# Layer 1's attention in two passes over pairs of heads on 64-row tiles, and full 32-row slots in the last layer's attention

## The chip, the cores and the metric

The kernel runs on one core of a Trainium2 chip. The metric is the device time of one execution, in microseconds (us). TensorE (PE) multiplies, VectorE (DVE), ScalarE (ACT) and GpSimd (POOL) work elementwise, SyncE (SP) issues transfers. All operands are f32 unless said otherwise; an f32 matmul stands in the trace as two MATMUL records (two halves), a bf16 one as a single record.

## The reference

A decoder of four layers on x (4 batches, 1024 rows, width 256) and a context (4, 77, 256). Each layer adds a gated attention and a gated feed-forward. The change is in two attentions.

Layer 1's attention (16 heads of width 64) takes its queries from the normed x and its keys and values from the 77 context rows followed by the 1024 rows of x, 1101 keys in all:

```
q, k, v = (heads(q) * scale, heads(k), heads(v))
sim = jnp.einsum('bhid,bhjd->bhij', q, k)
sim = jnp.where(mask_full[:, None, None, :], sim, max_neg)   # masks context keys only
attn = jax.nn.softmax(sim.astype(jnp.float32), axis=-1).astype(sim.dtype)
out = jnp.einsum('bhij,bhjd->bhid', attn, v)
out = out.transpose(0, 2, 1, 3).reshape(b, m, INNER) @ Wout
return layernorm(out, ln_o_g, ln_o_b)
```

Layer 3's first attention is causal self-attention with 16 heads of width 16 over the same 1024 rows; softmax, values and an output projection as above.

## The kernel before

The layers are stages, one after another, each with its own buffers, ended by a barrier. Within a stage every engine runs a list written by hand, and semaphores order them.

**Layer 1 (`long_attention`, tag L1a).** 32 passes (4 batches times 8 pairs of heads). A pass projects q, k and v of one pair into `qT`, `kT`, `V`; `qT` holds each head padded with 64 rows of zeros, so that one head's scores contract over all 128 rows. Then 16 units (2 heads times 8 tiles of 128 query rows) run in a pipeline. A unit on PE: nine transposes of the unit's exponentials (L1263), the context scores and the mask row of a later unit (L1246, L1247), its 1024 other scores (L1236), and the nine value products of the earlier unit (L1280). DVE takes the row maximum of 1101 scores (L1374), copies half of the transposes (L1439) and scales the output (L1382); ACT does the exponentials with their row sum (L1462) and the other copies (L1517). After eight pairs the outputs of a batch are transposed and projected into `y` (L1354, L1360).

**Layer 3 (`causal_attention`, tag L3a).** It already works in two passes over 16 groups of four heads, each head in a slot of 32 partitions of which it uses 16 (keys and queries, 17 with the row that carries the maximum) or 17 columns (values and the row sum). Pass one (`row_maxima`, L2165) computes scores with queries on partitions so that DVE can take row maxima (`largest`, L2245, L2248); pass two (`scores`, L2134) computes them with keys on partitions, four heads side by side in the array, ACT takes exponentials of the whole tile (L2345), and `values` (L2150) multiplies them without a transpose. Pass one of group n+1 runs between the steps of pass two of group n. All small jobs (`produce`/`consume`: projections Q, K, V, transposed maxima N, outputs) share one PSUM tile `i_ps` and are issued in the fixed order of `item`.

## Time and profile before

| what | value |
|---|---|
| median of 3 runs | 10966.92 us (10953.26 to 10976.17) |
| the profiled execution's own time | 10996.3 us |
| its span | 10994.5 us |
| PE busy over the span | 8499.6 us, 77% |
| DVE, ACT, POOL busy | 5009.6, 3276.3, 3055.2 us |
| mean granted TensorE clock | 0.843 of 2.4 GHz |

Times in the trace are microseconds from the start of the span. Busy shares are averages over stages with quite different limits, so each stage is read by itself. Granted clock 1.00 is 2.4 GHz and 0.50 is 1.2 GHz; values between are means over a stretch.

### The profile page before, as it was taken

How to read it: one execution, taken by the hardware profiler on the slowest of the kernel's cores; microseconds unless marked ns; L12 is line 12 of the kernel's file. 1: busy time of each engine (PE TensorE's matmuls, PEld its weight loads, DVE VectorE, ACT ScalarE, POOL GpSimd, SP SyncE). 2: the span in 40 equal slices, each digit the busy share in tenths (PEclk: the TensorE clock that was granted, in tenths of full speed). 3: DMA queues.
4: the chain of work that ended last, by engine and by line, in shares of the span. 5: the costliest groups of instructions: out<-in, count | busy, mean ns of one | idle time of the engine just before them, and what ended most of it. 6: DMA issues, size and time to landing. Idle time of an engine off the chain costs nothing. (4 is left out here: it accounts for less than half of the span.)

```text
span 10994.5 us, 125668 instructions
## 1 busy us (share of the span) xinstructions
PE 8499.6 (77%) x40906; PEld 5899.4 (54%) x40906; DVE 5009.6 (46%) x17102; ACT 3276.3 (30%) x7367; POOL 3055.2 (28%) x3121
## 2 busy tenths in 40 slices
PE   7855555555559999999999993966666779998894
PEld 4534444444437777777777772545555533333462
DVE  4644444444434333333333346354444545443457
ACT  2222222222223333333333332123323312222124
POOL 0067777777750000000000001026666610000000
PEclk9967777777769999999999996968888867776797
DMA  2067777777750000000000001138988810000100
GB/s 69 10 174 203 204 203 203 202 204 203 203 163 5 4 3 4 4 3 4 4 3 4 3 3 71 49 67 178 174 177 179 188 38 1 1 1 7 35 0 27
DMA packets 311881, 900.90 MB, mean 82 GB/s; under 512 B 53683, under 2 KB 110647, under 8 KB 309188
## 3 DMA queue, kind: packets, MB, share of 16 engines
q0 software_dynamic: 245760, 805.50, 29.0%
q1 hardware_dynamic: 65108, 81.79, 2.3%
q10 hardware_dynamic: 720, 10.49, 0.2%
q8 instruction: 88, 1.44, 0.1%
q14 instruction: 205, 1.67, 0.1%
HBM read 883.29 MB, written 14.29 MB: 82 GB/s over the span
## 5 line engine op out<-in xcount | busy, mean ns | idle before, releaser
L949 PE MATMUL L0e_o_ps<-L0e_ring,L0e_diag 128*128 128x256 f32 x4096 | 1414.7, 520 | 1101.8 <-ACT L0e_diag L897 1101.8
L738 POOL DMA_INDIRECT L0e_ring<-in_L_table,L0e_idx x2048 | 2022.4, 988 | 647.9 <-issue 607.4
L949 PEld LDWEIGHTS L0e_o_ps<-L0e_ring,L0e_diag 128*128 128x128 f32 x4096 | 1090.0, 272 | 1435.2 <-ACT L0e_diag L897 1142.0
L836 DVE CUSTOM_DVE_ANT_0 L0e_ring<-L0e_ring,L0e_hn 128x256 f32<-128x256 f32 x2048 | 731.2, 421 | 1335.4 <-DMA L0e_ring<-in_L_table,L0e_idx 1330.7
L1280 PEld LDWEIGHTS L1a_misc_ps<-L1a_V,L1a_PT 128*128 128x128 f32 (+1 forms) x9216 | 1126.0, 195 | 263.9 <-issue 214.3
L1280 PE MATMUL L1a_misc_ps<-L1a_V,L1a_PT 128*128 128x64 f32 (+1 forms) x9216 | 1111.5, 276 | 38.6 <-ACT L1a_PT L1517 38.6
L738 POOL DMA_INDIRECT L2e_ring<-in_L_table,L2e_idx x1024 | 996.4, 973 | 520.4 <-issue 299.8
L1236 PE MATMUL L1a_s_ps<-L1a_kT,L1a_qT 128*128 128x512 f32 x2048 | 1012.4, 617 | 0.0
L1587 POOL TENSOR_TENSOR x_res<-x_res,L1n_rows 128x256 f32 x32 | 27.5, 896 | 3388.8 <-DVE L1n_rows L1568 3388.8
L949 PE MATMUL L2e_o_ps<-L2e_ring,L2e_diag 128*128 128x256 f32 x2048 | 556.5, 433 | 483.2 <-ACT L2e_diag L897 482.7
L1462 ACT ACTIVATE L1a_E<-L1a_s_ps,L1a_nmax 128x1101 f32<-128x1101 f32 x512 | 604.0, 1180 | 960.0 <-DVE L1a_nmax L1374 960.0
L949 PEld LDWEIGHTS L2e_o_ps<-L2e_ring,L2e_diag 128*128 128x128 f32 x2048 | 442.5, 221 | 590.4 <-ACT L2e_diag L897 442.1
L1382 DVE TENSOR_SCALAR L1a_O<-L1a_misc_ps,L1a_rl 128x64 f32 x512 | 145.4, 284 | 1235.3 <-PE L1a_misc_ps L1280 1235.3
L1374 DVE TENSOR_REDUCE L1a_nmax<-L1a_s_ps 128x1 f32<-128x1101 f32 x512 | 663.1, 1295 | 43.0 <-PE L1a_s_ps L1247 43.0
L897 ACT ACTIVATE L0e_diag<-ident,L0e_w 128x128 f32<-128x128 f32 x2048 | 624.7, 388 | 0.6 <-issue 0.2
L836 DVE CUSTOM_DVE_ANT_0 L2e_ring<-L2e_ring,L2e_hn 128x256 f32<-128x256 f32 x1024 | 366.0, 421 | 537.2 <-DMA L2e_ring<-in_L_table,L2e_idx 537.1
L1263 PE MATMUL L1a_t_ps<-ident,L1a_E 128*128 128x128 f32 x4096 | 545.8, 277 | 26.8 <-DVE L1a_V L1406 18.0
L904 ACT ACTIVATE L0e_mid<-L0e_dot 128x8 f32<-128x8 f32 x256 | 53.1, 207 | 1695.7 <-DVE L0e_dot L836 1695.7
L1517 ACT COPY L1a_PT<-L1a_t_ps 128x512 f32<-128x512 f32 x512 | 299.5, 585 | 720.9 <-PE L1a_t_ps L1263 720.9
L2165 PE MATMUL L3a_a_ps<-L3a_kT,L3a_qT 16*128 16x512 f32 (+3 forms) x1536 | 454.6, 677 | 77.2 <-DVE L3a_pm L2248 39.1
L1263 PEld LDWEIGHTS L1a_t_ps<-ident,L1a_E 128*128 128x128 f32 x4096 | 471.0, 149 | 38.4 <-issue 25.2
L1236 PEld LDWEIGHTS L1a_s_ps<-L1a_kT,L1a_qT 128*128 128x128 f32 x2048 | 347.0, 189 | 267.0 <-issue 244.9
(494 smaller groups left out, 12256.1 us busy)
## 6 DMA issues: line engine op xcount, KB each, us to landing
L0e_ring<-in_L_table,L0e_idx POOLq DMA_INDIRECT x2048, 3.7
L1f_task<-in_L_tasks SPq DMA_DIRECT2D x10, 2048.0 KB, 7.5
L2e_ring<-in_L_table,L2e_idx POOLq DMA_INDIRECT x1024, 7.0
...
```

Source lines behind the costliest of these rows:

```text
L738: pool.indirect_dma_start(ring[:, (c % RC) * K + i, :], None, table, bass.IndirectOffsetOnAxis(ap=idx[u][:, e:e + 1], axis=0)).then_inc(ga ...
L836: tr = dve.tensor_tensor_reduce(down, down, hn[u][:, :], 1.0, 0.0, ALU.mult, ALU.add, dot[:, e:e + 1])
L897: cp = act.mul(diag[:, c % 2, i, :], core.ident[:, :], w[:, e:e + 1])
L949: mm = pe.matmul(o_ps[u][:, :], diag[:, c % 2, i, :], ring[:, (c % RC) * K + i, D:2 * D], start=(c == 0 and i == 0), stop=(c == NC - 1 and ...
L1236: mm = pe.matmul(s_ps[:, at:at + z - a], qT[:, j, i * P:(i + 1) * P], kT[:, a:z], start=True, stop=not diag)
L1263: mm = pe.transpose(t_ps[x][0:z - a, (k - g[0]) * P:(k - g[0] + 1) * P], E[m % 2][:, at:at + z - a], core.ident[:, :])
L1280: mm = pe.matmul(o_ps[m % 2], PT[m % 2][0:z - a, k, :], V[0:z - a, k, j * hd:(j + 1) * hd], start=(k == 0), stop=(k == len(ks) - 1))
L1374: dve.tensor_reduce(nmax[:, u:u + 1], s_ps[:, s_at[u]:s_at[u] + tiles_of(units[m][1])[-1][1]], AX.X, ALU.max, negate=True).then_inc(max_re ...
L1382: dve.tensor_scalar(O[:, i, bass.ds(g * VW + j * hd, hd)], o_ps[m % 2], rl[:, m:m + 1], None, ALU.mult).then_inc(o_done, 1)
L1462: act.activation(E[u][:, 0:kn], s_ps[:, s_at[u]:s_at[u] + kn], ACT.Exp, bias=nmax[:, u:u + 1], accum_out=l[:, m:m + 1]).then_inc(e_ready, 1)
L1517: act.copy(PT[m % 2][0:rows, gr[0]:gr[-1] + 1, :], t_ps[x][0:rows, 0:len(gr) * P].rearrange("p (k q) -> p k q", q=P)).then_inc(tc_act, 1)
L2165: mm = pe.matmul(a_ps[:, h, 0:z - a], qT[n % 3][r, i * P:(i + 1) * P], kT[n % 3][r, a:z], start=True, stop=True)
```

## The change

Layer 1 gets a function of its own, `pair_attention`, built like the causal one. A pair of heads occupies 64 partitions each. Pass one (`row_maxima`) computes, for each of 8 query tiles and three cuts of the keys (512, 512, 77), the scores of both heads from a 64-row contraction each; DVE takes the maxima (`largest`). `negated` turns the maxima negative and splits them into three bf16 parts; item N transposes them into `mxT`. Pass two runs 18 steps a pair (2 halves of 512 queries times 9 key tiles): `scores` is one f32 product per head plus a bf16 product of `onesb` and `mxT`, which adds the negative maximum; ACT takes exponentials into a ring of three tiles `ET`; `values` multiplies with 64 columns of `V` per head; DVE adds the exponentials of the key tiles into `acc` (`summed`), item L sums `acc` over partitions on PE with `onesf`, and DVE takes the reciprocal and multiplies (`consume`, kind L). The output arrives already transposed, so the transposes before the output projection (item Y) go. The mask of the context keys is added on DVE in pass one and as the bias of the exponential in pass two. The 32 pairs are written out, with no loop.

In `causal_attention` a head now uses all 32 partitions of its slot in scores and maxima and 32 columns in values; the additional rows and columns hold zeros.

```diff
+def pair_attention(core, tag, A, y, affine, cxT, mask_row):
+    nc = core.nc
+    HD, NG, QB = 64, 8, 512
+    NB_ = B * NG
+    KT = S + SC
+    NK = TB + 1
+    NS = 2 * NK
+    scale = HD ** -0.5
+    cuts = [(0, 512), (512, S), (S, KT)]
+    maxima = [(i, c) for i in range(TB) for c in range(3)]
+    NM = len(maxima)
+    def due(s):
+        return [m for m in range(NM) if m * NS // NM == s]
...
+    def item(n, s, mid):
+        b, g = n // NG, n % NG
+        if n == -2 and (s, mid) in ((0, True), (0, False), (1, True), (1, False), (2, True)):
+            return {(0, True): ("mask", 0, 0), (0, False): ("H", 0, 0), (1, True): ("H", 0, 1), (1, False): ("H", 0, 2),
+                    (2, True): ("H", 0, 3)}[s, mid]
+        if mid:
+            if s == 1 and 0 <= n < NB_:
+                return "N", n, 1
+            if s == 2 and 1 <= n <= NB_:
+                return "L", n - 1, 1
+            if s == 10 and -1 <= n < NB_ - 1:
+                return "N", n + 1, 0
+            if s == 11 and 0 <= n < NB_:
+                return "L", n, 0
+            if n >= NG and g == 0 and s in (3, 4, 5, 6, 7, 8, 9, 12):
+                return "Y", b - 1, (3, 4, 5, 6, 7, 8, 9, 12).index(s)
+            return None
+        if n + 2 < NB_:
+            if 3 <= s <= 4:
+                return "Q", n + 2, s - 3
+            if 5 <= s <= 7:
+                return "K", n + 2, s - 5
+            if 8 <= s <= 10:
+                return "V", n + 2, s - 8
+        if n >= 0 and g == NG - 3 and b + 1 < B and 12 <= s <= 15:
+            return "H", b + 1, s - 12
+        return None
...
+    def adds(g):
+        return g // NK * (NK - 1) + max(g % NK, 1)
...
+        ET = [st.sb(f"ET{u}", [P, 2, QB]) for u in range(3)]
+        acc = [st.sb(f"acc{u}", [P, 2, QB]) for u in range(2)]
...
+        s_ps = [st.ps(f"s_ps{u}", [P, 2, QB]) for u in range(2)]
+        a_ps = st.ps("a_ps", [P, 2, 512])
+        o_ps = st.ps("o_ps", [P, QB])
+        i_ps = st.ps("i_ps", [P, 512])
...
+            def scores(n, s):
+                g = n * NS + s
+                qb, k = s // NK, s % NK
+                if k == 0:
+                    pe.wait_ge(item_done, at["N", n, qb] + 1)
+                if g >= 2:
+                    pe.wait_ge(exp_done, g - 1)
+                a, z = k * P, min(k * P + P, KT)
+                q = slice(qb * QB, (qb + 1) * QB)
+                for h in range(2):
+                    r = slice(h * HD, (h + 1) * HD)
+                    pe.matmul(s_ps[g % 2][0:z - a, h, :], kT[n % 3][r, a:z], qT[n % 3][r, q], start=True, stop=False)
+                for h in range(2):
+                    r = slice(h * HD, (h + 1) * HD)
+                    mm = pe.matmul(s_ps[g % 2][0:z - a, h, :], onesb[r, 0:z - a], mxT[n % 2][r, q], start=False, stop=True)
+                mm.then_inc(s_ready, 1)
+            def values(n, s):
+                g = n * NS + s
+                qb, k = s // NK, s % NK
+                pe.wait_ge(exp_done, g + 1)
+                if k == 0 and g:
+                    pe.wait_ge(ot_done, 2 * n + qb)
+                rows = min(KT - k * P, P)
+                for h in range(2):
+                    c = slice(h * HD, (h + 1) * HD)
+                    mm = pe.matmul(o_ps[c, :], V[n % 3][0:rows, k, c], ET[g % 3][0:rows, h, :], start=(k == 0), stop=(k == NK - 1))
+                mm.then_inc(pv_done, 1)
+            def row_maxima(n, m):
+                i, c = maxima[m]
+                a, z = cuts[c]
+                x = n * NM + m
+                if x:
+                    pe.wait_ge(a_done, x)
+                if m == 0:
+                    pe.wait_ge(item_done, at["V", n, 2] + 1)
+                for h in range(2):
+                    r = slice(h * HD, (h + 1) * HD)
+                    mm = pe.matmul(a_ps[:, h, 0:z - a], qT[n % 3][r, i * P:(i + 1) * P], kT[n % 3][r, a:z], start=True, stop=True)
+                mm.then_inc(a_ready, 1)
...
+                elif kind == "N":
+                    pe.wait_ge(mx_ready, 2 * n + x + 1)
+                    for t in range(4):
+                        mm = pe.transpose(i_ps[:, t * P:(t + 1) * P], mxs[x][:, t, :], core.ident[:, :])
+                elif kind == "L":
+                    pe.wait_ge(add_done, (2 * n + x + 1) * (NK - 1))
+                    for h in range(2):
+                        mm = pe.matmul(i_ps[h * HD:(h + 1) * HD, :], onesf[:, :], acc[x][:, h, :], start=True, stop=True)
...
+            for n in range(-2, NB_ + 1):
+                for s in range(NS):
+                    if 0 <= n < NB_:
+                        scores(n, s)
+                    slots = due(s) if 0 <= n + 1 < NB_ else []
+                    for m in slots[:1]:
+                        row_maxima(n + 1, m)
+                    if item(n, s, True):
+                        produce(item(n, s, True))
+                    if 0 <= n < NB_ and s:
+                        values(n, s - 1)
+                    elif 1 <= n and s == 0:
+                        values(n - 1, NS - 1)
+                    for m in slots[1:]:
+                        row_maxima(n + 1, m)
+                    if item(n, s, False):
+                        produce(item(n, s, False))
...
+            def largest(n, m):
+                i, c = maxima[m]
+                dve.wait_ge(a_ready, n * NM + m + 1)
+                if c < 2:
+                    ins = dve.tensor_reduce(pm[:, i, :, c], a_ps[:, :, :], AX.X, ALU.max)
+                else:
+                    for h in range(2):
+                        ins = dve.tensor_tensor_reduce(junk[:, h, :], a_ps[:, h, 0:SC], mask_all[:, n // NG, :], 1.0, 2 * MASKED,
+                                                       ALU.add, ALU.max, pm[:, i, h, 2:3])
+                ins.then_inc(a_done, 1)
+            def negated(n, half):
+                dve.drain()
+                if n:
+                    dve.wait_ge(item_ready, at["N", n - 1, half] + 1)
+                rows = [mxs[half][:, :, i::HD] for i in range(3)]
+                dve.tensor_reduce(rows[0], pm[:, 4 * half:4 * half + 4, :, :], AX.X, ALU.max, negate=True)
+                dve.drain()
+                for i in range(2):
+                    dve.tensor_copy(part[:, i, :, :], rows[i])
+                    dve.drain()
+                    ins = dve.tensor_tensor(rows[i + 1], rows[i], part[:, i, :, :], ALU.subtract)
+                    if i == 0:
+                        dve.drain()
+                ins.then_inc(mx_ready, 1)
+            def summed(n, s):
+                g = n * NS + s
+                qb, k = s // NK, s % NK
+                dve.wait_ge(exp_done, g + 1)
+                if k == 0:
+                    return
+                rows = min(KT - k * P, P)
+                if k == 1:
+                    dve.tensor_tensor(acc[qb][:, :, :], ET[(g - 1) % 3][:, :, :], ET[g % 3][:, :, :], ALU.add).then_inc(add_done, 1)
+                else:
+                    dve.wait_ge(add_done, adds(g) - 1)
+                    dve.tensor_tensor(acc[qb][0:rows, :, :], acc[qb][0:rows, :, :], ET[g % 3][0:rows, :, :],
+                                      ALU.add).then_inc(add_done, 1)
...
+                elif kind == "N":
+                    dve.tensor_copy(mxT[n % 2][:, x * QB:(x + 1) * QB], i_ps[:, :]).then_inc(item_done, 1)
+                else:
+                    dve.reciprocal(rL[:, :], i_ps[:, :]).then_inc(item_done, 1)
+                    dve.wait_ge(ot_done, 2 * n + x + 1)
+                    dve.wait_ge(item_done, at[what] + 1)
+                    dve.tensor_tensor(OT[:, n % NG, x * QB:(x + 1) * QB], OTu[x][:, :], rL[:, :], ALU.mult).then_inc(on_done, 1)
...
+            for n in range(-2, NB_ + 1):
+                for s in range(NS):
+                    slots = due(s) if 0 <= n + 1 < NB_ else []
+                    for m in slots[:1]:
+                        largest(n + 1, m)
+                    if item(n, s, True):
+                        consume(item(n, s, True))
+                    for m in slots[1:]:
+                        largest(n + 1, m)
+                    if 0 <= n < NB_ and s:
+                        summed(n, s - 1)
+                    elif 1 <= n and s == 0:
+                        summed(n - 1, NS - 1)
+                    if item(n, s, False):
+                        consume(item(n, s, False))
+                    if 0 <= n + 1 < NB_ and s in (NS // 2 - 1, NS - 1):
+                        negated(n + 1, int(s == NS - 1))
...
+            def exponentials(n, s):
+                g = n * NS + s
+                k = s % NK
+                act.wait_ge(s_ready, g + 1)
+                if g >= 3:
+                    act.wait_ge(pv_done, g - 2)
+                    act.wait_ge(add_done, adds(g - 3))
+                if k < TB:
+                    act.activation(ET[g % 3][:, :, :], s_ps[g % 2][:, :, :], ACT.Exp).then_inc(exp_done, 1)
+                else:
+                    b = n // NG
+                    act.activation(ET[g % 3][0:SC, :, :], s_ps[g % 2][0:SC, :, :], ACT.Exp,
+                                   bias=mask_col[:, b:b + 1]).then_inc(exp_done, 1)
+            def store_values(n, qb):
+                act.wait_ge(pv_done, n * NS + (qb + 1) * NK)
+                if n:
+                    act.wait_ge(on_done, 2 * (n - 1) + qb + 1)
+                act.copy(OTu[qb][:, :], o_ps[:, :]).then_inc(ot_done, 1)
...
@@ -1616,8 +2015,8 @@
-        long_attention(core, "L1a", {k: A["L1_" + k] for k in ("wq", "wk", "wv", "wo")}, y, 2, 64, 64, 64 ** -0.5,
-                       affine=affine, cxT=cxT, mask_row=mask_row)
+        weights = {k: A["L1_" + k] for k in ("wq", "wk", "wv", "wo")}
+        pair_attention(core, "L1a", {**weights, "mask": A["mask"]}, y, affine, cxT, mask_row[:, :])
@@ -1987,7 +2386,7 @@
-    VC = HD + 1
+    VC = SLOT
@@ -2108,7 +2507,8 @@
-                pool.memset(V[u][:, :, :, HD:VC], 1.0)
+                pool.memset(V[u][:, :, :, HD:HD + 1], 1.0)
+                pool.memset(V[u][:, :, :, HD + 1:VC], 0.0)
@@ -2130,7 +2530,7 @@
-                    r = slice(j * SLOT, j * SLOT + HD + 1)
+                    r = slice(j * SLOT, (j + 1) * SLOT)
@@ -2161,7 +2561,7 @@
-                    r = slice(j * SLOT, j * SLOT + HD)
+                    r = slice(j * SLOT, (j + 1) * SLOT)
```

PE in the steady part of layer 1, before: one unit (`L1a_t_ps` transposes of the exponentials `L1a_E`, `L1a_s_ps` scores, `L1a_misc_ps` the output).

```order
L1263 MATMUL L1a_t_ps<-ident,L1a_E 128x128 x8
L1259 REGISTER_ALU
L1263 MATMUL L1a_misc_ps<-ident,L1a_E 77x128
L1246 MATMUL L1a_s_ps<-L1a_kT,L1a_qT 128x77
L1247 MATMUL L1a_s_ps<-L1x_mask_row,L1a_onesb 128x77
L1236 MATMUL L1a_s_ps<-L1a_kT,L1a_qT 128x512 x2
L1269 REGISTER_ALU
L1280 MATMUL L1a_misc_ps<-L1a_V,L1a_PT 128x64 x9
```

After: steps 2 and 3 of a pair, up to the first query projection of a later pair (`L1a_a_ps` pass one, `L1a_s_ps` pass two, `L1a_i_ps` item L and then item Q).

```order
L1743 MATMUL L1a_s_ps<-L1a_qT,L1a_kT 128x512 x2
L1746 MATMUL L1a_s_ps<-L1a_mxT,L1a_onesb 128x512 x2
L1773 MATMUL L1a_a_ps<-L1a_kT,L1a_qT 128x512 x2
L1809 MATMUL L1a_i_ps<-L1a_acc,L1a_onesf 64x512 x2
L1759 MATMUL L1a_o_ps<-L1a_ET,L1a_V 64x512 x2
L1743 MATMUL L1a_s_ps<-L1a_qT,L1a_kT 128x512 x2
L1746 MATMUL L1a_s_ps<-L1a_mxT,L1a_onesb 128x512 x2
L1773 MATMUL L1a_a_ps<-L1a_kT,L1a_qT 128x512 x2
L1759 MATMUL L1a_o_ps<-L1a_ET,L1a_V 64x512 x2
L1773 MATMUL L1a_a_ps<-L1a_kT,L1a_qT 128x77 x2
L1795 MATMUL L1a_i_ps<-L1a_kvT,L1a_wq 128x512 x2
```

The nine transposes of each unit are gone and a second computation of the scores stands in the row; the value product has 512 columns instead of 64.

DVE in the steady part of layer 1, before: one unit.

```order
L1382 TENSOR_SCALAR L1a_O<-L1a_misc_ps,L1a_rl 128x64
L1436 REGISTER_ALU
L1438 RECIPROCAL L1a_rl<-L1a_l 128x1
L1439 COPY L1a_PT<-L1a_t_ps 128x512
L1373 REGISTER_ALU
L1374 TENSOR_REDUCE L1a_nmax<-L1a_s_ps 128x1
```

After: the same steps 2 and 3 (L1844 and L1847 maxima of pass one, L1903 and L1906 the item L, L1876 the first sum of exponentials).

```order
L1844 TENSOR_REDUCE L1a_pm<-L1a_a_ps 128x2
L1903 RECIPROCAL L1a_rL<-L1a_i_ps 128x512
L1906 TENSOR_TENSOR L1a_OT<-L1a_OTu,L1a_rL 128x512
L1876 TENSOR_TENSOR L1a_acc<-L1a_ET 128x1024
L1844 TENSOR_REDUCE L1a_pm<-L1a_a_ps 128x2
L1847 ISA L1a_junk,L1a_pm<-L1a_a_ps,L1a_mask_all 128x77
L1847 ISA L1a_pm 128x1
```

Copies out of PSUM are gone from DVE; between two maxima now stand the reciprocal of a whole 128x512 tile, a product and a sum over 128x1024.

PE in layer 3's causal attention, before: step 7 of a group (`L3a_s_ps` pass two, `L3a_a_ps` pass one, `L3a_o_ps` values, `L3a_i_ps` projection).

```order
L2134 MATMUL L3a_s_ps<-L3a_qT,L3a_kT 128x512 x4
L2165 MATMUL L3a_a_ps<-L3a_kT,L3a_qT 128x512 x2
L2150 MATMUL L3a_o_ps<-L3a_ET,L3a_V 17x512 x4
L2165 MATMUL L3a_a_ps<-L3a_kT,L3a_qT 128x256 x2
L2187 MATMUL L3a_i_ps<-L3a_kvT,L3a_wk 128x512 x2
```

After: the same step.

```order
L2534 MATMUL L3a_s_ps<-L3a_qT,L3a_kT 128x512 x4
L2565 MATMUL L3a_a_ps<-L3a_kT,L3a_qT 128x512 x2
L2550 MATMUL L3a_o_ps<-L3a_ET,L3a_V 32x512 x4
L2565 MATMUL L3a_a_ps<-L3a_kT,L3a_qT 128x256 x2
L2587 MATMUL L3a_i_ps<-L3a_kvT,L3a_wk 128x512 x2
```

The order is the same, with other line numbers; the value product goes from 17 to 32 columns a head (the contraction rows of the scores, 17 and 16 before and 32 now, don't stand in these rows).

## Rows read from the trace of the kernel before

**Rows 1.** Windows: length, busy us of PE, PEld, DVE, ACT, POOL, granted clock, DMA.

```profile
3310.00:6550.00 3240.00, 3145.48 (x19354) 2419.12 (x19352) 1241.32 (x2206) 1165.88 (x2254) 0.00 (x0) 0.98 0.01 4
8988.00:10060.00 1072.00, 1001.29 (x5004) 387.62 (x5002) 535.29 (x1546) 304.15 (x259) 0.00 (x0) 0.74 0.00 1
9591.20:9632.00 40.80, 39.33 (x237) 15.76 (x236) 23.71 (x55) 12.91 (x11) 0.00 (x0) 1.00 0.00 1
9632.20:9666.00 33.80, 31.75 (x140) 12.69 (x140) 15.90 (x56) 10.94 (x10) 0.00 (x0) 0.50 0.00 1
```

**Rows 2.** Timeline: start, length; first work of layer 1's attention, first after it.

```profile
3279.67 1.80 POOL L1208 MEMSET L1a_qT<- 128x2048 f32 x1 [47.23 <-POOLq L110]
...
6655.68 10.55 DVE L1556 BATCH_NORM_STATS2 L1n_stats<-L1x_y  x32 [0.62 <-PEq L1122]
```

**Rows 3.** Timeline, PE: one unit of layer 1's attention.

```profile
5505.11 1.04 PE L1263 MATMUL L1a_t_ps<-ident,L1a_E 128*128 128x128 f32 x8
...
5506.10 0.34 PE L1246 MATMUL L1a_s_ps<-L1a_kT,L1a_qT 128*128 128x77 f32 x2
5506.38 0.20 PE L1247 MATMUL L1a_s_ps<-L1x_mask_row,L1a_onesb 1*128 x1
5506.51 1.98 PE L1236 MATMUL L1a_s_ps<-L1a_kT,L1a_qT 128*128 128x512 f32 x4
5508.33 2.12 PE L1280 MATMUL L1a_misc_ps<-L1a_V,L1a_PT 128*128 128x64 f32 x18
5510.29 1.04 PE L1263 MATMUL L1a_t_ps<-ident,L1a_E 128*128 128x128 f32 x8
```

**Rows 4.** Timeline, PE: layer 3's causal attention at full clock.

```profile
9605.24 1.14 PE L2134 MATMUL L3a_s_ps<-L3a_qT,L3a_kT 17*128 17x512 f32 x8
9606.20 1.02 PE L2165 MATMUL L3a_a_ps<-L3a_kT,L3a_qT 16*128 16x512 f32 x4
9607.15 1.99 PE L2211 MATMUL L3a_i_ps<-L3a_wo,L3a_oT 128*128 128x256 f32 x8
9609.08 1.05 PE L2150 MATMUL L3a_o_ps<-L3a_ET,L3a_V 128*17 128x512 f32 x8
9610.06 0.91 PE L2165 MATMUL L3a_a_ps<-L3a_kT,L3a_qT 16*128 16x384 f32 x4
9610.90 1.98 PE L2187 MATMUL L3a_i_ps<-L3a_kvT,L3a_wk 128*128 128x512 f32 x4
9612.82 0.93 PE L2134 MATMUL L3a_s_ps<-L3a_qT,L3a_kT 17*128 17x384 f32 x8
```

**Rows 5.** Timeline, PE: a bf16 product of 512 columns in layer 3.

```profile
10704.82 0.38 PE L446 MATMUL L3c_s_ps<-L3x_cM,L3x_cM_ones 96*128 96x512 bf16 x1
10705.04 1.88 PE L442 MATMUL L3c_s_ps<-L3x_M,L3c_hT 128*128 128x512 f32 x4
```

**Rows 6.** Timeline, PE: value projection of layer 1, four tiles.

```profile
3599.86 2.05 PE L1302 MATMUL L1a_t_ps<-L1a_wv,L1a_kvT 128*128 128x128 f32 x16 [0.38 <-DVE L1a_kT L1402]
3601.75 1.88 PE L1236 MATMUL L1a_s_ps<-L1a_kT,L1a_qT 128*128 128x512 f32 x4
```

**Rows 7.** Timeline, PE at 1.2 GHz: maxima set after a wait for VectorE.

```profile
8937.70 1.22 PE L2165 MATMUL L3a_a_ps<-L3a_kT,L3a_qT 16*128 16x256 f32 x4 [1.33 <-DVE L3a_pm L2245]
```

**Rows 8.** Groups by form, DVE: count, busy us, mean ns, idle before.

```profile
L2245 DVE TENSOR_REDUCE L3a_pm<-L3a_a_ps 128x2 f32<-128x1024 f32 x128 | 156.9, 1226 | 123.9 <-PE L3a_a_ps L2165 118.3
...
L2248 DVE CUSTOM_DVE_ANT_0 L3a_junk<-L3a_a_ps,L3a_cmask 128x128 f32<-128x128 f32 x512 | 126.4, 284 | 41.8 <-PE L3a_a_ps L2165 41.5
...
L358 DVE TENSOR_TENSOR L3c_E<-L3c_s_ps,L3c_mx 128x1232 f32<-128x1232 f32 x32 | 46.1, 1442 | 2.4
...
L2298 DVE RECIPROCAL L3a_rl<-L3a_i_ps 128x16 f32<-128x16 f32 x32 | 8.1, 253 | 14.8 <-PE L3a_i_ps L2202 14.8
...
L363 DVE RECIPROCAL L2a_l<-L2a_l 128x1 f32<-128x1 f32 x32 | 5.2, 164 | 2.4
```

**Rows 9.** Groups by form, ACT, layer 3's causal attention.

```profile
L2345 ACT ACTIVATE L3a_ET<-L3a_s_ps 128x1024 f32<-128x1024 f32 x30 | 30.7, 1023 | 128.2 <-DVE L3a_s_ps L2256 128.2
```

168 lines of the change are left out of this document (added).

## The prediction

> **What bounds the kernel now.** I read the page first (busy shares in slices, with the granted clock), then windows over the two stages that the change touches, then the timeline of PE inside each, then the groups by form for the prices. In layer 1's attention PE is busy 3145 of 3240 us at a granted clock of 0.98, while DVE is busy 1241 and ACT 1166 [rows 1]. PE is the bound, at full clock; only fewer columns through the array can help. The stage runs from 3279.7 to 6655.7, 3376 us [rows 2]. One unit takes 5.18 us (5505.11 to 5510.29): 0.99 for nine transposes, 0.41 for context scores and mask, 1.82 for 1024 scores, 1.96 for the values [rows 3]. Scores contract over 128 rows of which 64 are zeros, and the value products fill the array with 64 columns at a time: 18 records there cost more than the 1024 scores.
>
> In layer 3's causal attention PE is busy 1001 of 1072 us but at a granted clock of 0.74. A stretch of 40.8 us with four 512-column projections on all 128 rows stands at 1.00, the next 33.8 us, with only 16- and 17-wide tiles and a few transposes, at 0.50, and PE is busy 96% and 94% in them [rows 1]. So there the clock is the loss, not idle time.
>
> **What the change removes and adds in layer 1.** No trace shows 64-row tiles; layer 3 shows 16- and 17-row and 17-column ones. There four heads of 512 score columns take 0.96 us (9605.24 to 9606.20), two heads of maxima 0.95, four heads of values 0.98, against 0.91 for one 512-column product on the whole array (half of 1.82) [rows 3, 4]: tiles on separate rows or columns run side by side. For a pair on 64-row tiles I take the same 0.95 to 0.98. Bounds: 0.91 from below, 1.90 if the two heads run one after the other. The bf16 product that adds the maximum takes 0.22 us for 512 columns [rows 5]; for two heads side by side 0.22, at most 0.44.
>
> One pair on PE after the change, at full clock:
> - scores 18 x (0.96 + 0.22) = 21.2
> - values 18 x 0.98 = 17.6
> - pass one, long: 16 x 0.95 = 15.2; short (77 keys): 8 x 0.28 (the 77-column product, rows 3) = 2.2
> - items: N eight transposes at 0.11 [rows 3] = 0.9; L 2 x 0.98 = 2.0; Q 2 x 1.92 = 3.8 and K 3.8 + 2 x 0.28 = 4.4 [rows 4]; V 2 x 1.89 and a ninth tile 0.47 = 4.3 [rows 6]; Y eight 256-column products, twice 1.93 [rows 4] = 3.9; H 0.3
>
> Sum 75.8. At the clock of 0.98 that this stage has now: 77.3.
>
> Next the waits, since pass one has a single PSUM tile. After a maxima set PE can send the next only when DVE has read it: a wait of 1.33 us from the set's recorded end is seen [rows 7], about 1.43 after PE could go on. In the order, what PE has in between is scores (1.18) or values (0.98). Steps with two long sets or a long and a short one (0, 3, 9, 12) have only values between: 0.45 lost each; after steps 0 and 15 scores cover all but 0.25. Steps 3 and 12 are worse, because item L puts a reciprocal of 512 columns on DVE. A reciprocal costs 164 ns for 1 column and 253 for 16 [rows 8]: 5.9 ns a column, so 3.2 us for 512 (bounds: 0.6 like another pass of 512 columns, 8.1 if 253 ns per 16 held throughout; I take the slope, since both rows lie on it). Behind it stand a product (0.6), the sum (1.2, from 1442 ns for 1232 columns) and the next maxima (1.23): released about 6.7 us after item L. PE reaches its next set after 0.98 + 1.18 + 0.95 + 0.98 = 4.1, so it waits 2.65. Waits per pair: 2 x 2.65 + 2 x 0.45 + 2 x 0.25 = 6.7.
>
> The Trainium skill (VectorE: DVE Perf Modes, First, the fixed hardware budget) says that a reciprocal repeats its divide eight times; read as eight cycles a column, an estimate by that page is 4.4 us for 512. The sum by it would be 2 x 1.2 x 32 = 77 us longer. The rows show 5.9 ns a column, under six cycles, and I go by them.
>
> Pair: 77.3 + 6.7 = 84.0; 32 pairs 2688. Ahead of them: loads and the first rows about 10 + 8, eight projections with their copies, one after the other, about 22, then a turn of pass one alone, 16 x (0.95 + 1.43) + 8 x 1.1 = 47 at full clock, 62 at half: 100 in all. Behind them: a last item L and eight items Y of 3.9 with a copy, 43. The stage: 2831 us against 3376, **545 us less**.
>
> Beside PE's 84 us DVE has 16 x 1.23 + 16 sums x 1.2 + 2 reciprocals x 3.2 + four passes of 512 (2.4) + 16 masked maxima at under 0.28 (4.5) [rows 8] + small ones in `negated` (3) = 55 us, and ACT 18 x 1.02 [rows 9] + 11 copies of half that size, under 30. Both are hidden but for the places above. Exponentials of step s have all of PE's step until `values` wants them. Weights of the next pairs (three transfers a pair) have a pair's time; DMA is at 1% in this stage [rows 1].
>
> **Layer 3.** The edits add no matmul. Weight loads of values go from 17 to 32 columns; PEld is busy 388 of 1072 us, 78 ns a load [rows 1], beside PE, so I cost this at nothing; uncovered, 15 more columns on 1536 loads would be some 10 ns each, four side by side: 4 us. What can change is the clock. Mean 0.74 means 52% of 1072, 557 us, at 1.2 GHz. If tiles of full 32 rows and columns hold the clock as the full-width products do, that part speeds up. If PE alone counted it would halve (-279). But DVE is busy 15.9 of the 33.8 us in the slow stretch [rows 1], so at double speed it is as long as PE and its hand-offs show. Between a halving and nothing I take 0.64 of the old time, which leaves DVE busy at 0.73 there against 0.58 in the stretch now at 1.00: 557 x 0.36 = **200 us less**. Bounds: 0 and 279.
>
> **The sum.** 10996.3 (the profiled execution's own time; its span is 10994.5) - 545 - 200 = 10251. That execution is 29 us above the median of the runs shown, 10966.9. Forecast: **10222 us**.
>
> **Rivals.**
> 1. The last layer's clock stays at 0.74. For: the maxima sets still fill two of four slots, and the additional rows are zeros. Against: in layer 1 the zero-padded queries run at 0.98 [rows 1]. Then 10422.
> 2. VectorE sets the pace in layer 1. The Trainium skill (TensorEngine Tiling (Array Packing), PSUM Bottleneck) says that tiling speeds TensorE but not the emptying of PSUM, which may become the bottleneck. As rows: 1.23 us of DVE for every 0.95 us set of pass one [rows 4, 8], in one PSUM tile. If every wait is twice what I worked out (the sums or the reciprocal dearer, or a late hand-off repeated), 32 x 6.7 = +214: 10436. Against: 55 us of DVE in 84.
> 3. Reciprocals as cheap as other passes: most of 2 x 2.65 goes, 10222 - 150 = 10072.
> 4. **Slower.** Layer 1's clock falls to layer 3's 0.74, because tiles that share the array hold it as badly at 64 rows as at 16. Then PE needs 75.8 / 0.74 = 102.4 and some waits of 5 remain: 107 x 32 + 150 = 3574, 198 over today, and layer 3 gains nothing: 11165. It decides from a mean clock of about 0.79 down (3376 - 150 = 3226, 101 a pair, less 5). Against: both heads together fill all rows and columns in every set of layer 1, while in layer 3 the slow stretch had 17 of 32.
> 5. The two heads' tiles run one after the other: (18 + 18 + 16) x 0.95 + 18 x 0.22 + 2.2 = 56 us a pair more, 12010. The four-wide sets of layer 3 [rows 4] speak against it.
>
> **How the numbers follow.** My forecast 0.62 (its own range 10090 to 10360: bf16 sets up to +127 (18 x 0.22 x 32), layer 3 between -279 and -100, waits by a few us a pair); rival 1 0.13, rival 2 0.12, rival 3 0.05, rival 4 0.05, rival 5 0.03. The range 10060 to 10450 takes in rivals 1 to 3 and leaves about 0.13 out. A change under 0.2% (22 us) can't be told from none here. Faster 0.91, within it 0.01, slower 0.08.
>
> **What the profile after would show.** Layer 1's attention some 2830 us long, PE busy above 90% at a clock near 0.98; two heads' score records starting within some ns of each other and the next set 0.95 us later; the reciprocal of 512 columns at 3.2 us, and PE idle some 2.6 us for DVE's maxima in the two steps after item L; layer 3's attention at a clock above 0.95 and some 200 us shorter. Wrong would be: sets at 1.9 us; a clock in layer 1 that alternates; PE waiting for DVE in most steps; layer 3 as long as before.

## The result and the profile after

| | median us | runs |
|---|---|---|
| before | 10964.2 | 10953.3 to 10976.2, 4 runs |
| changed | 10265.3 | 10259.4 to 10272.8, 4 runs |

The ratio is 0.9363, with a 95% interval of 0.9346 to 0.9379: 699 us less, against a forecast of 745 less (10222). The profiled execution has a span of 10258.9 us against 10994.5.

Three windows of the changed kernel: layer 1's attention from its first instruction to its last, the same stage without its two ends, and layer 3's causal attention as in [rows 1] (columns as there).

```profile
3286.00:6113.00 2827.00, 2581.41 (x11713) 1032.13 (x11713) 1666.57 (x2597) 791.21 (x961) 1.23 (x4) 0.96 0.02 5
3400.00:6050.00 2650.00, 2457.65 (x11238) 970.49 (x11239) 1617.08 (x2511) 763.11 (x917) 0.00 (x0) 0.97 0.02 5
8391.00:9320.00 929.00, 835.95 (x4942) 335.35 (x4940) 523.83 (x1522) 301.74 (x256) 0.00 (x0) 0.90 0.00 1
```

Layer 1's attention takes 2827 us where it took 3376 [rows 2], 549 less. Layer 3's goes from a granted clock of 0.74 to 0.90. Its ends, read from the timeline as in [rows 2], give 1116 us against 1255, 139 less. The remaining difference of the two spans, some 50 us, lies mainly in a stage that no edit touches (layer 2's experts, 1537 us in the profile of before, 1466 to 1500 in the twelve others of this study, 1499.5 in experiment 1, which leaves layer 1 as it was). Part of it is the one profiled execution of before, which stood 29 us over its median; why that stage took longer there is not shown.

The timeline of PE in the changed kernel, at the place the prediction was most exact about: behind item L (the sums of the exponentials), in step 3.

```profile
4991.75 1.08 PE L1809 MATMUL L1a_i_ps<-L1a_acc,L1a_onesf 128*64 128x512 f32 x4
4992.66 1.03 PE L1759 MATMUL L1a_o_ps<-L1a_ET,L1a_V 128*64 128x512 f32 x4
4993.62 1.13 PE L1743 MATMUL L1a_s_ps<-L1a_qT,L1a_kT 64*128 64x512 f32 x4
4994.58 0.38 PE L1746 MATMUL L1a_s_ps<-L1a_mxT,L1a_onesb 64*128 64x512 bf16 x2
4994.80 1.02 PE L1773 MATMUL L1a_a_ps<-L1a_kT,L1a_qT 64*128 64x512 f32 x4
4995.76 1.08 PE L1759 MATMUL L1a_o_ps<-L1a_ET,L1a_V 128*64 128x512 f32 x4
4999.55 0.71 PE L1773 MATMUL L1a_a_ps<-L1a_kT,L1a_qT 64*128 64x77 f32 x4 [2.72 <-DVE L1a_pm L1844]
5000.05 2.01 PE L1743 MATMUL L1a_s_ps<-L1a_qT,L1a_kT 64*128 64x512 f32 x4
5001.84 0.64 PE L1746 MATMUL L1a_s_ps<-L1a_mxT,L1a_onesb 64*128 64x512 bf16 x2
```

And DVE in the same microseconds:

```profile
4991.94 1.23 DVE L1844 TENSOR_REDUCE L1a_pm<-L1a_a_ps 128x2 f32<-128x1024 f32 x1 [3.12 <-PE L1a_a_ps L1773]
4993.08 3.35 DVE L1903 RECIPROCAL L1a_rL<-L1a_i_ps 128x512 f32<-128x512 f32 x1
4996.53 0.69 DVE L1906 TENSOR_TENSOR L1a_OT<-L1a_OTu,L1a_rL 128x512 f32<-128x512 f32 x1
4997.14 1.22 DVE L1876 TENSOR_TENSOR L1a_acc<-L1a_ET 128x1024 f32<-128x1024 f32 x1
4998.28 1.22 DVE L1844 TENSOR_REDUCE L1a_pm<-L1a_a_ps 128x2 f32<-128x1024 f32 x1
```

Scores of two heads take 0.96 us (4993.62 to 4994.58), the bf16 product 0.22, maxima 0.96: the tiles run side by side. The set at 4994.80 is read only at 4998.28, behind reciprocal, product and sum, and PE waits 2.72 us. What the prediction did not have stands in the last two rows: behind the wait the same scores take 1.79 us. Windows of the wait, of what follows it, and of a stretch 5 us later:

```profile
4996.80:4999.50 2.70, 0.03 (x2) 0.00 (x0) 2.70 (x3) 1.02 (x1) 0.00 (x0) 1.00 0.00 0
4999.60:5001.80 2.20, 2.20 (x8) 1.04 (x10) 1.50 (x5) 0.00 (x0) 0.00 (x0) 0.50 0.00 0
5004.60:5008.00 3.40, 3.40 (x18) 1.24 (x18) 2.62 (x4) 1.02 (x1) 0.00 (x0) 1.00 0.02 5
```

Here the granted clock falls to 0.50 (1.2 GHz) behind the wait and is back at 1.00 a few microseconds later. It does not do so each time. Of the 64 divisions 55 leave a wait of 2.7 us or more, 152 us together; 45 of the 55 are followed by a stretch at 0.50, 181 us together, and ten are not. The work right behind one of those ten, a wait of 2.72 us that ended at 5116.68:

```profile
5116.80:5119.60 2.80, 2.80 (x12) 1.25 (x14) 1.54 (x5) 0.52 (x1) 0.00 (x0) 1.00 0.00 0
```

Between 3400 and 6050 no stretch at 0.50 stands anywhere but behind such a wait. What tells the 45 from the ten is not shown. The sums between 3400 and 6050, waits first (line waited for: us, times, longest):

```profile
PE L1a_a_ps L1773 <- DVE L1a_pm L1844: 186.2, 174, 3.4
PE L1a_i_ps L1815 <- DVE L1a_rL L1903: 4.0, 6, 0.7
```

and the reciprocal by form (ns min/median/max):

```profile
L1903 DVE RECIPROCAL L1a_rL<-L1a_i_ps x64: 3347/3347/3358, 3447.7 to 6074.7; 128x512 f32<-128x512 f32 x64
```

### The profile page after: what moved, and what is told of

Its sections match the earlier page's. It is cut to its first block and busy times, and to the rows that moved or that the text cites. A ratio compares the mean times of both kernels' runs of the same rounds, so it can differ in the third digit from the quotient of the medians.

```text
span 10258.9 us, 104063 instructions
## 1 busy us (share of the span) xinstructions
PE 7632.8 (74%) x32587; PEld 4358.3 (42%) x32587; DVE 5395.1 (53%) x17421; ACT 2858.6 (28%) x5988; POOL 3068.8 (30%) x3125
## 5 line engine op out<-in xcount | busy, mean ns | idle before, releaser
L1844 DVE TENSOR_REDUCE L1a_pm<-L1a_a_ps 128x2 f32<-128x1024 f32 x512 | 627.3, 1225 | 856.4 <-PE L1a_a_ps L1773 853.4
L1773 PE MATMUL L1a_a_ps<-L1a_kT,L1a_qT 64*128 64x512 f32 (+1 forms) x3072 | 673.2, 516 | 205.5 <-DVE L1a_pm L1844 203.1
L1948 ACT ACTIVATE L1a_ET<-L1a_s_ps 128x1024 f32<-128x1024 f32 x512 | 524.3, 1024 | 1083.2 <-PE L1a_s_ps L1746 667.7
L1743 PE MATMUL L1a_s_ps<-L1a_qT,L1a_kT 64*128 64x512 f32 (+1 forms) x2304 | 665.7, 656 | 0.0
L1759 PE MATMUL L1a_o_ps<-L1a_ET,L1a_V 128*64 128x512 f32 (+1 forms) x2304 | 624.6, 621 | 4.6 <-ACT L1a_ET L1948 4.4
L1879 DVE TENSOR_TENSOR L1a_acc<-L1a_acc,L1a_ET 128x1024 f32<-128x1024 f32 (+1 forms) x448 | 545.0, 1217 | 8.4 <-ACT L1a_ET L1948 5.5
L1773 PEld LDWEIGHTS L1a_a_ps<-L1a_kT,L1a_qT 64*128 64x128 f32 x3072 | 287.3, 195 | 612.7 <-DVE L1a_pm L1844 365.1
L2565 PE MATMUL L3a_a_ps<-L3a_kT,L3a_qT 32*128 32x512 f32 (+3 forms) x1536 | 383.9, 579 | 99.9 <-DVE L3a_pm L2648 58.9
L2645 DVE TENSOR_REDUCE L3a_pm<-L3a_a_ps 128x2 f32<-128x1024 f32 (+3 forms) x320 | 289.9, 906 | 284.2 <-PE L3a_a_ps L2565 277.3
L2745 ACT ACTIVATE L3a_ET<-L3a_s_ps 128x2048 f32<-128x2048 f32 x192 | 278.6, 1451 | 569.1 <-DVE L3a_s_ps L2656 300.7
```

The lines of the kernel that those rows point to most:

```text
L1743: pe.matmul(s_ps[g % 2][0:z - a, h, :], kT[n % 3][r, a:z], qT[n % 3][r, q], start=True, stop=False)
L1759: mm = pe.matmul(o_ps[c, :], V[n % 3][0:rows, k, c], ET[g % 3][0:rows, h, :], start=(k == 0), stop=(k == NK - 1))
L1773: mm = pe.matmul(a_ps[:, h, 0:z - a], qT[n % 3][r, i * P:(i + 1) * P], kT[n % 3][r, a:z], start=True, stop=True)
L1844: ins = dve.tensor_reduce(pm[:, i, :, c], a_ps[:, :, :], AX.X, ALU.max)
L1879: dve.tensor_tensor(acc[qb][0:rows, :, :], acc[qb][0:rows, :, :], ET[g % 3][0:rows, :, :], ALU.add).then_inc(add_done, 1)
L1948: act.activation(ET[g % 3][:, :, :], s_ps[g % 2][:, :, :], ACT.Exp).then_inc(exp_done, 1)
```

## The experiments

A stage's length is from its first instruction to the next stage's first, in one profiled execution.

**1. The last layer's edits alone (three rounds).** The kernel before, with

```
-    VC = HD + 1
+    VC = SLOT
...
-                    r = slice(j * SLOT, j * SLOT + HD + 1)
+                    r = slice(j * SLOT, (j + 1) * SLOT)
...
-                    r = slice(j * SLOT, j * SLOT + HD)
+                    r = slice(j * SLOT, (j + 1) * SLOT)
```

> The kernel before with the last layer's edits alone: score and maxima tiles of 32 rows, value tiles of 32 columns; layer 1 is untouched. Theory: the changed kernel's gain of 139 us in layer 3's attention (1255 to 1116 us, granted clock 0.74 to 0.90) comes from these edits alone. Then the run takes 10964 - 139 = 10825 us (ratio 0.987), the stage 1116 us at a clock of 0.90. Rival: the clock in layer 3 is set by what ran long before, so that layer 1's rewrite took part in it: then the stage stays near 1255 us at 0.74 and the time near 10960. Layer 2's expert stage, which was 58 us shorter in the changed kernel's profile though no edit touches it: if that is chance from run to run, it comes out anywhere between 1480 and 1537 us here.

Measured: 10830.5 us against 10965.0, ratio 0.9874 (0.9858 to 0.9891). Layer 3's attention: 1119.5 us, over its whole length

```profile
8844.00:9964.00 1120.00, 972.40 (x5507) 393.19 (x5508) 586.04 (x1700) 335.27 (x289) 5.60 (x10) 0.87 0.01 2
```

So layer 3's gain is its own, 135 us of the 699; the rival, by which layer 1's rewrite takes part in it, falls. The other 564 come with the rewrite (549 of them in its own stage). The untouched expert stage took 1499.5 us here.

**2. The division in quarters (three rounds).** Item L copies its sums out of PSUM, the reciprocal follows in four pieces (t from 0 to 3), one in each of the next four steps:

```
-                    dve.reciprocal(rL[:, :], i_ps[:, :]).then_inc(item_done, 1)
+                    dve.tensor_copy(sumL[:, :], i_ps[:, :]).then_inc(item_done, 1)
...
+                    c = slice(t * P, (t + 1) * P)
+                    dve.reciprocal(rL[:, c], sumL[:, c]).then_inc(rl_done, 1)
```

> The changed kernel, with item L's reciprocal of 512 columns (3348 ns on DVE in one piece) replaced by a copy out of PSUM (about 0.6 us) and four reciprocals of 128 columns, one in each of the next four steps, the product following in the fifth. Theory: PE's waits of about 2.7 us in steps 3 and 12 come from this one long DVE instruction that stands ahead of the next maxima; in pieces of 0.84 us they go, but for about 0.5 each: 32 pairs x 2 x 2.2 = 140 us less than the changed kernel, so 10125 us (ratio 0.986). Rival: DVE's load as such (some 57 of 78 us a pair) sets the pace; the waits only move to other steps, and the time stays within 30 us of the changed kernel's 10265.

Measured: 10038.8 us (10031.2 to 10044.7), 226 below the changed kernel; ratio to before 0.9155 (0.9140 to 0.9170). Its stage, from end to end and without its ends, and its waits:

```profile
3285.00:5892.00 2607.00, 2497.75 (x11713) 1006.00 (x11713) 1692.58 (x2851) 790.88 (x961) 0.84 (x4) 0.99 0.02 6
```

```profile
3400.00:5830.00 2430.00, 2367.35 (x11206) 943.49 (x11204) 1638.75 (x2752) 759.85 (x913) 0.00 (x0) 1.00 0.02 5
```

```profile
PE L1a_a_ps L1775 <- DVE L1a_pm L1846: 53.0, 174, 0.7
PE L1a_a_ps L1775 <- DVE L1a_pm L1849: 9.6, 32, 0.3
```

The stage is 220 us shorter, with the same 11713 matmuls. PE's idle time falls from 246 us (2827 - 2581) to 109 (2607 - 2498): 136, close to the 140 expected. PE's busy time falls by another 84 us although it does the same work: the clock goes from 0.96 to 0.99 (1.00 without the ends). Spread over the 64 divisions that is 2.1 us of standing still and 1.3 us of slow work each. DVE does more work than in the changed kernel (1693 against 1667 us) and the waits go all the same, which the rival (DVE's load as such) does not survive.

**3. Quarters, and the short maxima set first in its step (three rounds).**

```
-        return [m for m in range(NM) if m * NS // NM == s]
+        return [m for m in range(NM) if 2 * ((m + 1) // 3) + ((m + 1) % 3 == 2) == s]
```

> The same with the quarters, and pass one's sets dealt over the steps so that in a step with two sets the short one (77 keys) comes before the long one, so that DVE has a short reduction ahead of the second set rather than a long one. Theory: the waits of 0.3 to 0.5 us between two sets of one step shrink, 0.5 us a step over 8 such steps of a pair at most: some 50 us below the quarters alone, 10075 us (ratio 0.981 to the changed kernel). Rival: the order within a step makes no difference, because what a set waits for is DVE's whole queue: then the same 10125 us as the quarters alone, within 15.

Measured: 10032.1 us (10026.1 to 10040.2), ratio 0.9149 (0.9134 to 0.9164). The waits for DVE fall from 62.6 to 48.9 us, the stage is 11 us shorter and the time falls by 7 us, which the intervals do not tell from nothing. The theory's 50 us was wrong: only 63 us of waits were left at all, so there was never as much to win.

**4. The reciprocal replaced by a copy (one run).** This leaves the division out of the changed kernel.

```
-                    dve.reciprocal(rL[:, :], i_ps[:, :]).then_inc(item_done, 1)
+                    dve.tensor_copy(rL[:, :], i_ps[:, :]).then_inc(item_done, 1)
```

> The changed kernel without the division: item L copies the 512 sums from PSUM instead of taking their reciprocal, so the heads' outputs are multiplied by the sums. It prices the reciprocal with everything else in place. Theory: the DVE instruction goes from 3348 ns to about 0.6 us, PE's waits in steps 3 and 12 fall from 2.7 us to under 0.5: 32 x 2 x 2.3 = 147 us less, 10118 us. Rival: DVE's load as such sets the pace: less than 50 us.

Measured: 10031.8 us, 233 below the changed kernel, the stage 2595 us. With no division at all the stage is only 12 us shorter than with the division in quarters: the cost was one long instruction ahead of the next maxima, not DVE's total work. The 147 us expected left out the clock, as in experiment 2.

**5. Both heads on the same rows (one run).** In pass one of layer 1:

```
-                    r = slice(h * HD, (h + 1) * HD)
+                    r = slice(0, HD)
```

> The changed kernel, but in layer 1's pass one both heads of a pair read rows 0 to 63 (the second head's maxima are computed from the first head's rows), so that the two heads' products want the same rows of the array and only the PSUM tiles differ. Work and bytes are the same. Theory: two 64-row products take 0.96 us together only because they lie on different rows and run side by side; on the same rows a set takes 1.9 us, 16 sets a pair: 32 x 16 x 0.95 = 486 us more, less what covered PE's waits for DVE (up to 183 us): 10265 + 300 to 490, about 10670. Rival: the products are as fast one after the other (half the rows, half the time): no change, 10265 +- 20.

Measured: 10744.9 us, the stage 3328.3 us, 503 more. The maxima set between the same neighbours:

```profile
5203.78 1.88 PE L1773 MATMUL L1a_a_ps<-L1a_kT,L1a_qT 64*128 64x512 f32 x4
5205.58 1.08 PE L1759 MATMUL L1a_o_ps<-L1a_ET,L1a_V 128*64 128x512 f32 x4
```

1.80 us from start to start, against 0.96. Half the rows do not make a product faster; two tiles on different rows, at once, do. This was built for pass one's sets alone, and its 503 us are nearly all of the stage's gain of 549. The gain itself can be read from [rows 3] and the prediction's terms, which the rows of the changed kernel bear out: sixteen units of before cost a pair 15.8 us of transposes, 31.4 of value products and 35.7 of scores with context and mask; the changed pair has no transposes, 17.6 us of value products, and 38.6 for computing the scores twice. So the transposes and the narrow value products are what went (items N and L and the waits take part of that back), and the tiles side by side are why a second computation of the scores costs only some 3 us more than one did. For the value products, which lie side by side in columns, there is the row alone (0.96 us for both heads, 4992.66 to 4993.62) and no experiment.

**6 to 8. Which part of layer 3's edit lifts the clock (one run each).** From the changed kernel: value tiles back to 17 columns (the first pair of lines, and the memset of the additional columns goes); scores and maxima back to 17 and 16 rows (the second pair in `scores`, the third in `row_maxima`); maxima alone back to 16 rows (the third pair):

```
-    VC = SLOT
+    VC = HD + 1
...
-                    r = slice(j * SLOT, (j + 1) * SLOT)
+                    r = slice(j * SLOT, j * SLOT + HD + 1)
...
-                    r = slice(j * SLOT, (j + 1) * SLOT)
+                    r = slice(j * SLOT, j * SLOT + HD)
```

> The changed kernel with layer 3's value tiles at 17 columns again; scores and maxima stay on 32 rows. Two thirds of that stage's four-wide and two-wide sets are scores and maxima. Theory: clock goes by how much of the array works, rows and columns alike; rows were most of the edit (16 or 17 to 32 in three sets of four), so about two thirds of the 139 us stays: layer 3's attention near 1160 us, clock 0.84. Rival A: only the rows counted: 1116 us. Rival B: only the columns counted: 1255 us.

> The changed kernel with layer 3's scores on 17 rows and maxima on 16 again; value tiles stay at 32 columns. Theory: the columns are the smaller part: layer 3's attention near 1210 us, clock 0.79. Rival A: only the rows counted: 1255 us. Rival B: only the columns counted: 1116 us. If the parts add up, the gains here and with the rows alone make 139 us together; if full tiles are needed in every kind of set, both gain nearly nothing alone.

> The changed kernel with layer 3's maxima alone on 16 rows again; scores on 32 rows, values on 32 columns. The maxima sets use two of four slots, so they fill the array least. Theory: what is left of the low clock (0.90, not 1.00) hangs on the maxima sets, so taking 16 of their 32 rows away costs much of the gain: the stage 60 to 100 us longer than 1116, clock 0.82 to 0.85. Rival: the low stretches hang on the stage's idle times (128 us of waits) and on items, and the maxima's rows don't matter: within 10 us of 1116.

Measured: 10240.2, 10409.4 and 10320.4 us. Windows over the whole stage, in this order, with the kernels before and changed ahead of them:

```profile
8873.00:10128.00 1255.00, 1135.73 (x5505) 443.72 (x5506) 588.91 (x1700) 335.58 (x289) 2.33 (x8) 0.72 0.01 2
```

```profile
8275.00:9391.00 1116.00, 967.02 (x5507) 391.09 (x5508) 586.22 (x1700) 335.38 (x289) 5.60 (x10) 0.87 0.01 2
```

```profile
8255.00:9374.00 1119.00, 969.87 (x5507) 386.11 (x5508) 586.27 (x1700) 335.20 (x289) 2.33 (x8) 0.86 0.01 2
```

```profile
8258.00:9543.00 1285.00, 1170.21 (x5508) 459.68 (x5508) 588.44 (x1700) 335.52 (x289) 5.60 (x10) 0.70 0.01 2
```

```profile
8260.00:9453.00 1193.00, 1065.26 (x5508) 425.16 (x5508) 587.67 (x1699) 335.53 (x289) 5.60 (x10) 0.78 0.01 2
```

The columns are worth nothing (1119 with 17, 1116 with 32), against my theory of a third; the rows are worth everything, and the maxima's rows alone 77 us. That wider value tiles without the rows came out 30 us above before (clock 0.70 against 0.72) stays open: one profile of each, where the six profiles of this stage as the changed kernel has it (that kernel and experiments 1 to 5) lie between 1115 and 1125. DVE and ACT are as busy in all five; what moves is PE's busy time, with its clock, while its idle time grows from 119 us to 149 between before and changed.

**9. Maxima on 64 rows (five rounds).** Built on experiment 3, with the 17 columns. The keys are stored twice more, with the even or the odd heads' rows at zero, and a set of two heads reads all 128 rows:

```
-                    j = 2 * pair + h
-                    r = slice(j * SLOT, (j + 1) * SLOT)
-                    mm = pe.matmul(a_ps[:, h, 0:z - a], qT[n % 3][r, i * P:(i + 1) * P], kT[n % 3][r, a:z],
+                    r = slice(2 * h * SLOT, 2 * (h + 1) * SLOT)
+                    mm = pe.matmul(a_ps[:, h, 0:z - a], qT[n % 3][r, i * P:(i + 1) * P], kZ[pair][n % 2][r, a:z],
...
```

> The kernel with the quarters and the short sets first, and in layer 3 two more copies of the keys: one with the odd heads' rows at zero, one with the even heads' rows at zero. Each maxima product then reads 64 rows of queries and keys (its own head and the zeroed neighbour), so that a set of two fills all 128 rows; the columns, the sums and the number of sets stay. Value tiles go back to 17 columns to make room. It costs 64 more ACT instructions of some 0.7 us beside PE (ACT is busy 335 of 1116 us). Theory: the array's rows in use, zeros included, carry the clock; the maxima sets are the last that leave half of them idle (16 rows each: 0.78, 32: 0.87, so 64: near 1.00). Some 290 us at 1.2 GHz go, of which half is the gain when PE is the bound, less waits for DVE that grow (99 to 128 us from before to the changed kernel): layer 3's attention from 1118 to about 1010 to 1040 us, the time from 10032 to about 9940. Rival A: the clock falls with the waits, not the rows; the stage stays within 15 us of 1118. Rival B: ACT's extra copies hold up the next item and PE: the stage gets longer.

Measured: 9997.5 us (9995.1 to 10011.4), ratio 0.9138 (0.9125 to 0.9151). The interval overlaps that of experiment 3, so in the time of the whole kernel the step can't be told from its parent with certainty; what follows rests on the stage. Over the whole stage, and without its ends as in [rows 1]:

```profile
8029.00:9127.00 1098.00, 945.15 (x5507) 348.19 (x5508) 586.46 (x1709) 374.61 (x353) 1.92 (x8) 0.94 0.01 2
8145.00:9055.00 910.00, 818.68 (x4941) 297.21 (x4936) 525.13 (x1531) 334.50 (x312) 0.00 (x0) 0.97 0.00 1
```

The clock rose to 0.94, from 0.87, which rules out rival A; the stage shrank by 19 us only, where 80 to 110 were expected. Where the rest went can be estimated from the traces: PE's busy time, less half of the part that stands at 0.50, is what its work takes at full clock. In experiment 3 that is 842 us (969 busy, 254 of it slow), here 889 (945 busy, 111 slow). So the clock gave back 72 us and the work grew by 48. The timelines show one place where it grows. The changed kernel, then this one, at full clock: a maxima set of 128 columns and the scores of 512 behind it.

```profile
8977.26 0.38 PE L2565 MATMUL L3a_a_ps<-L3a_kT,L3a_qT 32*128 32x128 f32 x2
8977.27 0.70 PE L2534 MATMUL L3a_s_ps<-L3a_qT,L3a_kT 32*128 32x512 f32 x2
8977.47 0.28 PE L2565 MATMUL L3a_a_ps<-L3a_kT,L3a_qT 32*128 32x128 f32 x2
8977.58 1.02 PE L2534 MATMUL L3a_s_ps<-L3a_qT,L3a_kT 32*128 32x512 f32 x6
8978.36 1.13 PE L2565 MATMUL L3a_a_ps<-L3a_kT,L3a_qT 32*128 32x512 f32 x4
```

```profile
8723.03 0.49 PE L2582 MATMUL L3a_a_ps<-L3a_kZ,L3a_qT 64*128 64x128 f32 x4
8723.46 1.14 PE L2552 MATMUL L3a_s_ps<-L3a_qT,L3a_kT 32*128 32x512 f32 x8
8724.53 1.13 PE L2582 MATMUL L3a_a_ps<-L3a_kZ,L3a_qT 64*128 64x512 f32 x4
```

1.10 us against 1.50. The set on slots 2 and 3 and the scores of slots 0 and 1 run at once in the changed kernel; a set that fills all rows has nothing beside it. Whether going from 64-row tiles to 32-row tiles costs something of its own is not separated from this.

**10 and 11. That overlap, sought (five rounds each).** Experiment 3 with the scores issued from the slots that the set before them leaves free, and experiment 9 with 64 rows only in a step's first set:

```
-                for j in range(HG):
+                last = maxima((s - 1) % NS)[1][1]
+                for j in ((0, 1, 2, 3) if last else (2, 3, 0, 1)):
```

In experiment 11 that order is (0, 2, 1, 3) or (1, 3, 0, 2), and a step's second set (x is 1) reads one head's slot of `kT` again:

```
+                    r, keys = slice(2 * h * SLOT, 2 * (h + 1) * SLOT), kZ[pair][n % 2]
+                    if x:
+                        r, keys = slice((2 * h + pair) * SLOT, (2 * h + pair + 1) * SLOT), kT[n % 3]
...
```

> The kernel with the quarters and the short sets first; in layer 3 a step's scores are issued from the slots that the maxima set before them does not use (slots 2, 3, 0, 1 behind a set of slots 0 and 1). In the profile of the changed kernel a maxima set on slots 2 and 3 and the scores of slots 0 and 1 behind it start within 0.03 us of each other and take 1.1 us together where 1.5 is the sum. Theory: 32-row tiles of different kinds share the array when their rows differ, so the same happens behind sets of slots 0 and 1: 0.3 us in two steps a group without an item between, 16 groups, some 10 to 15 us, so about 10020 (10032 without). Rival: what follows a set waits for ACT or for the array anyway: no change, 10032 within 5.

> The kernel with maxima on 64 rows, but only in the first set of each step; the second set, behind which scores may stand, is on 32-row tiles again (heads of one parity), and the scores start from the slots of the other parity. Theory: the maxima on 64 rows lifted the clock from 0.87 to 0.94 and yet saved only 19 us of layer 3's attention, since 64-row sets fill the rows and nothing runs beside them (1.50 us for a 128-column set and 512-column scores, 1.10 with 32-row tiles). With the overlap back in 5 or so steps a group, 0.35 us each, 16 groups: 28 us less than 9997, about 9970, if the clock stays above 0.92. Rival: the clock falls back to 0.88 or so and eats it: 9997 to 10015.

Measured: 10018.7 us (10002.1 to 10028.4), ratio 0.9139 (0.9125 to 0.9154), the stage 1112 us; and 9998.4 us (9993.4 to 10007.1), ratio 0.9127 (0.9114 to 0.9141), the stage 1088 us:

```profile
8037.00:9125.00 1088.00, 920.53 (x5507) 354.38 (x5508) 586.54 (x1710) 374.90 (x353) 2.33 (x8) 0.94 0.01 2
```

The line is experiment 11's. Experiment 10's theory is not borne out: PE's work at full clock, estimated as above, is 842 us in it as in experiment 3, so the overlap gained nothing in total, and 6 us of the stage are within what profiles of an unchanged stage differ by. In experiment 11 that work falls from 889 to 869 us and PE is busy 25 us less than in experiment 9, as the theory has it; longer waits (for DVE's maxima 95 us there, 106 here) gave part of it back, and the stage is 11 us shorter where 28 were expected. In the time of the whole kernel neither step can be told from its parent. The best versions, 9 and 11, are at 0.913 to 0.914 of before; by the ratios that is 2.4 to 2.5% below the changed kernel, and most of it is the quarters.

## Why the prediction held, and where it did not

The forecast held: 10222 us against 10265, inside the range. Its mechanism held in layer 1. In layer 3 one step of it failed.

**A pair of heads on PE.** Set times of 0.96, 0.22 and 0.96 us were right to a hundredth, and experiment 5 shows why for the maxima. Two windows, from the first score of pass two to the last value product, 32 pairs, in the changed kernel and in experiment 2:

```profile
3391.70:6072.70 2681.00, 2484.69 (x11354) 978.25 (x11352) 1633.94 (x2532) 774.38 (x927) 0.00 (x0) 0.97 0.02 5
3389.60:5855.70 2466.10, 2401.67 (x11352) 953.27 (x11352) 1659.59 (x2784) 773.92 (x927) 0.00 (x0) 1.00 0.02 5
```

At a clock of 1.00 a pair keeps PE busy 75.1 us (2401.67 / 32), where 75.8 was worked out.

**The waits.** 2.65 us was forecast behind item L, 2.72 stands in the row. Over the 32 pairs PE is idle 196 us, 6.1 a pair, where 6.7 was said; all but 9 us of it are waits for DVE's maxima. The reciprocal of 512 columns took 3.35 us (forecast 3.2, from the slope of two small forms). The Trainium skill (VectorE: DVE Perf Modes, First, the fixed hardware budget), read as eight cycles a column, had given an estimate of 4.4; 945 ns for 128 columns (experiment 2, from SBUF) and 3347 for 512 (from PSUM) make 6.3 ns a column, and the measurement decides against that reading.

**The sum of layer 1.** Forecast 545 us less, measured 549. The ends were right (105 us ahead of the pairs against 100, 41 behind them against 43), and so was the pair, 83.8 us against 84.0. That the pair came out so exactly is partly luck. The step "At the clock of 0.98 that this stage has now: 77.3" allowed 1.5 us a pair for a clock taken over from the kernel before, whatever the waits. Measured, the clock costs 83 us over 32 pairs (2484.69 - 2401.67), 2.6 a pair, and it is tied to the waits: it goes when they go. The products (0.7 a pair under the forecast) and the waits (0.6 under) made up for the 1.1 over. The prediction named "a clock in layer 1 that alternates" as a sign of being wrong; the clock did alternate, 45 times, and the small mean loss (0.97) hid it. Hence rival 3 (cheap reciprocals), priced at 150 us, was worth 233 when built (experiment 4), and 226 by cutting the division in four. A page of the Trainium skill bears on it (TensorE: Matmul & The Clock Gate, HAM oscillation): it describes a wait that lets the clock fall, so that the work behind it starts slow. These rows agree in 45 of 55 waits, with a wait for VectorE in the place of one for DMA.

**Layer 3.** Here the forecast was off: 200 us less, measured 139 in the profile and 135 in experiment 1. The step that failed is "tiles of full 32 rows and columns hold the clock as the full-width products do", by which all of the 557 us at 1.2 GHz would speed up. In the window of [rows 1] the clock came to 0.90 and not above 0.95: the trace of before has 567 us at 0.50 there (557 by the mean clock), the changed kernel 188. The share of 0.64 for the part that does speed up was about right: the window shrank by 143 us, which makes 0.62 of the old time for the other 379 us. What holds the clock down is the maxima sets, which still use two slots of four. The prediction named that under rival 1 and gave it no size. Experiments 8 and 9 do, over the whole stage: maxima on 16 rows a head 0.78, on 32 rows 0.87, on 64 rows 0.94, and 0.97 in experiment 9's window without the ends. But a clock above 0.95 would not have brought the 200 us this way either, since filling the rows cost 48 us of PE's work in experiment 9. The columns, which the sentence names in one breath with the rows, did nothing. The weight loads of 32 columns cost nothing that shows (1116 us with them, 1119 without), as said.

**The rivals.** Rival 1 (clock stays) was half a rival: the clock rose two thirds of the way. Rival 2 (VectorE sets the pace): waits came out slightly under the forecast. The Trainium skill (TensorEngine Tiling (Array Packing), PSUM Bottleneck) names the right neighbour all the same: after the change 188 of the 196 us that PE is idle in the 32 pairs are waits for DVE to empty the maxima's PSUM tile. Most of that was the long reciprocal in front of it, though, and some 63 us are left when it is cut up (experiment 2). Rivals 4 and 5 fell: the clock was 0.97, and tiles in series are what experiment 5 had to build.
